# Lower tiles' experts moved into the gather loop, two images and three tiles a turn, and a bit-wise shift cut into pieces

### What is the reference?

```python
h = (x_flat @ W_gat).reshape(M, HEADS, NUM_EXPERTS)
src = jnp.concatenate([edge_index[0], loops]); dst = jnp.concatenate([edge_index[1], loops])
e = jax.nn.leaky_relu(a_src[src] + a_dst[dst], negative_slope=0.2)
ee = jnp.exp(e - e_max[dst])
alpha = ee / (denom[dst] + 1e-16)
agg = jax.ops.segment_sum(h[src] * alpha[:, :, None], dst, num_segments=M)...
topk_s, topk_i = jax.lax.top_k(scores, TOP_K)
for ei in range(NUM_EXPERTS):
    g = jnp.where(topk_i == ei, w, 0.0).sum(-1)
    hh = jax.nn.gelu(x @ W1[ei] + b1[ei], approximate=False)
    out = out + g[..., None] * (hh @ W2[ei] + b2[ei])
```

### What does the change do?

The class `Outputs` is gone and the sort gets `None` in its place. The weights are loaded at the gather loop's start. The lower tiles' experts become `low_tensor` and `low_scalar`, three tiles a turn in turns 17 to 38 (`LOW`, `TILES`). The image code moves to a class `Images`, two images a turn in turns 0 to 16 (`AT_ONCE`), in a somewhat different order on each engine; gates' groups are in turns 18 to 25 (`WEIGHED`), and their transpose goes to the unused half (`spare`) of the PSUM bank `beside`. Upper tiles' experts are three a turn in turns 39 to 60 (`HIGH`). In `Ends` the scan of turn 1 and the shift's bits go in pieces of 256 columns (`PIECE`), behind the turn's other VectorE work; the bits are in turns 38, 39 and 60 to 65; `moved` and `gap` lie in `spare` as float32, `bit` and `lag` stay in SBUF. The shift is 202 pieces of four operations in all: for the bits 0 to 6 each 18 pieces, then 17, 17, 16, 14, 10 and 2. `finish_lower`, the mixer and the sort itself are as before.

```diff
-class Outputs:
...
-    BLOCKS, GROUP, FIRST = WIDTH // P, 7, CHUNKS - 4
-    BITS = (range(0, 5), range(5, 9), range(9, SHIFT_BITS))
-    def __init__(self, nc, ctx, half, kept, x):
+    BLOCKS, GROUP, PIECE = WIDTH // P, 7, 256
+    BITS = {38: (0,), 39: (1,), 60: (2,), 61: (3, 4), 62: (5, 6), 63: (7, 8), 64: (9, 10), 65: (11, 12)}
+    def __init__(self, nc, ctx, half, kept, x, spare):
...
+        self.moved, self.gap = spare, spare
...
+        self.lag, self.bit = flow[:, 0:RUN], flow[:, RUN:RUN+self.PIECE]
...
-            go(v.tensor_tensor_scan(self.lag, self.gap, self.gap, self.lead[:, :], ALU.add, ALU.max)); settle()
-            go(v.tensor_tensor(word[:, P:WIDTH], self.lag, kept.start[:, :], ALU.mult)); settle()
-        elif k < CHUNKS - 1:
-            for b in self.BITS[k - self.FIRST]:
-                B = 1 << b
-                far, near = word[:, B:WIDTH], word[:, 0:WIDTH-B]
-                go(v.tensor_scalar(bit[:, B:WIDTH], far, b, 1, ALU.logical_shift_right, ALU.bitwise_and)); settle()
-                go(v.tensor_tensor(moved[:, B:WIDTH], far, bit[:, B:WIDTH], ALU.mult)); settle()
-                go(v.tensor_tensor(far, far, moved[:, B:WIDTH], ALU.subtract)); settle()
-                go(v.tensor_tensor(near, near, moved[:, B:WIDTH], ALU.add)); settle()
+            before = self.lead[:, :]
+            for i, a in enumerate(range(0, RUN, self.PIECE)):
+                cols, held = slice(a, min(a + self.PIECE, RUN)), self.carried[:, i%2:i%2+1]
+                gap = self.gap[:, 0:cols.stop-a]
+                go(v.tensor_scalar(gap, kept.start[:, cols], -1.0, 1.0, ALU.mult, ALU.add)); settle()
+                go(v.tensor_tensor_scan(self.lag[:, cols], gap, kept.start[:, cols], before, ALU.add, ALU.max)); settle()
+                go(v.scalar_tensor_tensor(out=word[:, P+a:P+cols.stop], in0=gap, scalar=0.0, in1=self.lag[:, cols], op0=ALU.is_equal, op1=ALU.mult))
+                go(v.tensor_copy(held, self.lag[:, cols.stop-1:cols.stop])); settle()
+                before = held
...
+    def shift(self, v, k):
+
+        word, go = self.word, self.go
+        def settle():
+            v.wait_ge(self.S["dv"], self.n)
+        for b in self.BITS[k]:
+            B = 1 << b
+            for a in range(B, WIDTH, self.PIECE):
+                size = min(self.PIECE, WIDTH - a)
+                far, near, bit, moved = word[:, a:a+size], word[:, a-B:a-B+size], self.bit[:, 0:size], self.moved[:, 0:size]
+                go(v.tensor_scalar(bit, far, b, 1, ALU.logical_shift_right, ALU.bitwise_and)); settle()
+                go(v.tensor_tensor(moved, bit, far, ALU.mult)); settle()
+                go(v.tensor_tensor(far, far, moved, ALU.subtract)); settle()
+                go(v.tensor_tensor(near, near, moved, ALU.add)); settle()
...
-        near = ps("near", [P, 512]); beside = ps("beside", [P, HEADS * COLS])[:, :]
+        near = ps("near", [P, 512]); side = ps("beside", [P, 512]); beside, spare = side[:, 0:HEADS*COLS], side[:, HEADS*COLS:512]
...
-        PLAN = ((0, 6, 1), (6, 30, 4), (30, 38, 1), (38, 62, 4), (62, CHUNKS + 1, 1))
+        PLAN = ((0, 4, 1), (4, 12, 4), (12, 18, 1), (18, 26, 4), (26, 38, 4), (38, 40, 1), (40, 60, 4), (60, CHUNKS + 1, 1))
...
+                    if isinstance(k, int) and k in ends.BITS:
+                        ends.shift(v, k)
...
-    IMAGES, GROUP, SECOND = 32, 4, 34
...
+    AT_ONCE, WEIGHED, LOW, HIGH, TILES = 2, 18, 17, 39, 3
...
+    def steps(self, k, at):
+
+        return [(k * self.AT_ONCE + j, at * self.AT_ONCE + j) for j in range(self.AT_ONCE)] if at * self.AT_ONCE < self.IMAGES + 2 else []
+    def weighs(self, at):
+
+        return self.WEIGHED <= at < self.WEIGHED + self.WEIGHINGS
+    def slots(self, first, at):
+
+        return [n for n in range(self.TILES * (at - first), self.TILES * (at - first + 1)) if 0 <= n <= TOKEN_TILES]
...
+        self.images.start_sync(sp)
+        self.weights.sync(sp, S["w"])
+        self.gates.sync(sp)
...
+        for s, a in self.steps(k, at):
+            self.images.sync(sp, s, a)
+        for n in self.slots(self.LOW, at):
+            t = n + 12 * turn
+            if n == 0:
+                sp.wait_ge(S["ag"], self.IMAGES)
+                sp.wait_ge(S["sx"], 16 * self.IMAGES)
+                sp.wait_ge(S["sn"], 16 * self.IMAGES)
+                self.load_low(sp, 0, 0)
+            need(sp, S["kept"], EXPERTS * t)
+            sp.sem_inc(S["go"], 1)
+            if n >= 1:
+                sp.dma_start(self.kept_d[t - 1], self.kept[:, (n - 1) % 2, :, :]).then_inc(S["ls%d" % ((n - 1) % 2)], 16)
+            if n + 1 < TOKEN_TILES:
+                self.load_low(sp, n + 1, turn)
...
+    def load_low(self, sp, n, turn):
+        sp.dma_start(self.ltn[:, n % 2, :], self.norm_d[n // 2 + 6 * turn, :, (n % 2) * TOK:(n % 2 + 1) * TOK]).then_inc(self.S["l%d" % (n % 2)], 16)
...
+    def low_hidden(self, pe, n, turn, e):
+
+        if e == 0:
+            pe.wait_ge(self.S["l%d" % (n % 2)], 16 * (n // 2 + 1) + 96 * turn)
         for f in range(HID):
-            last = pe.matmul(self.hid_ps[:, e % 2 * HID + f, :], self.weights.w1[:, e, f*P:(f+1)*P], self.tn[:, u, :], start=True, stop=True)
+            last = pe.matmul(self.hid_ps[:, e % 2 * HID + f, :], self.weights.w1[:, e, f*P:(f+1)*P], self.ltn[:, n % 2, :], start=True, stop=True)
+        last.then_inc(self.S["lhid"], 1)
+    def low_tensor(self, pe, n, turn):
+        S, t = self.S, n + 12 * turn
+        if n == 0:
+            self.low_hidden(pe, 0, 0, 0)
+            self.low_hidden(pe, 0, 0, 1)
+        for e in range(EXPERTS):
+            pe.wait_ge(S["lgel"], EXPERTS * t + e + 1)
+            need(pe, S["kept"], EXPERTS * t + e - 1)
+            for f in range(HID):
+                for b in range(BLKS):
+                    last = pe.matmul(self.ly_ps[:, e % 2, b*P:(b+1)*P], self.lhh[:, e % 2 * HID + f, b*P:(b+1)*P], self.weights.w2[:, e, f, :],
+                                     start=(f == 0 and b == 0), stop=(f == HID - 1 and b == BLKS - 1))
+            last.then_inc(S["ly"], 1)
+            if e + 2 < EXPERTS:
+                self.low_hidden(pe, n, turn, e + 2)
+            elif n + 1 < TOKEN_TILES:
+                self.low_hidden(pe, n + 1, turn, e + 2 - EXPERTS)
+    def low_scalar(self, act, n, turn):
+        S, t = self.S, n + 12 * turn
+        def keep(e):
+            act.wait_ge(S["ly"], EXPERTS * t + e + 1)
+            if e == 0:
+                need(act, S["ls%d" % (n % 2)], 16 * (n // 2) + 96 * turn)
+            act.activation(self.kept[:, n % 2, e, :], self.ly_ps[:, e % 2, :], ACT.Copy).then_inc(S["kept"], 1)
+        for e in range(EXPERTS):
+            act.wait_ge(S["lhid"], EXPERTS * t + e + 1)
+            need(act, S["ly"], EXPERTS * t + e - 1)
+            for f in range(HID):
+                m = e % 2 * HID + f
+                last = act.activation(self.lhh[:, m, :], self.hid_ps[:, m, :], ACT.Gelu, bias=self.weights.b1[:, e, f:f+1])
+            last.then_inc(S["lgel"], 1)
+            if e:
+                keep(e - 1)
+        keep(EXPERTS - 1)
...
-        with ExitStack() as c0:
-            sort_keys(nc, edges, keys[0], 0, flag[:, :], gathers, Outputs(nc, c0, weights, norm, kept, TOKEN_TILES))
+        if True:
+            sort_keys(nc, edges, keys[0], 0, flag[:, :], gathers, None)
```

More of the change, by code:

```diff
@@ L478, in sync @@
         sp.wait_ge(loaded, 64)
-class Outputs:
[L484 to L567, removed]
-            u()
@@ L1149, in attention @@
         wgt = sb("wgt", [P, HEADS, EXPERTS, COLS]); out = sb("out", [P, 2, COLS, ROW])
-        ends = Ends(nc, during, half, keys, x)
+        ends = Ends(nc, during, half, keys, x, spare)
         S = dict(during.enter_context(semaphores(nc, f"e{half}", "const idx mask init proc dif exp top out st0 st1 last free")))
@@ new lines, in start_sync, with start_gpsimd, sync @@
+    def start_sync(self, sp):
+        for q in range(2):
+            self.load(sp, q, q)
+    def start_gpsimd(self, pool, cleared):
+        pool.memset(self.sg1[:, :, :], 0.0).then_inc(cleared, 1)
+    def sync(self, sp, s, a, rows=None):
+        S = self.S
+        if self.there(a, 1):
+            need(sp, S["xm"], s)
+            sp.dma_start(self.mid_d[s + (self.first - 1), :, :], self.xm).then_inc(S["sx"], 16)
+            if a + 1 < self.count:
+                self.load(sp, s + 1, (a + 1) % 2)
+        if self.there(a, 2):
+            need(sp, S["tn"], s - 1)
+            sp.dma_start(self.norm_d[s + (self.first - 2), :, :], self.tn).then_inc(S["sn"], 16)
+            if rows: rows(sp, s - 2)
@@ L1686, in tensor @@
             last.then_inc(S["c1"], 1)
[L1687 to L1698 removed]
+        u()
@@ L1701, in tensor @@
             last.then_inc(S["c2"], 1)
[L1702 to L1703 removed]
+        u()
+        if self.there(a, 2):
+            need(pe, S["n3"], s - 1)
+            self.turned(pe, self.ln2, self.xt2, S["u3"])
+        u()
+        if self.there(a, 2):
+            need(pe, S["tn"], s - 1)
```

(15 more changed lines are left out.)

508 lines of the change are left out of this document (270 added, 238 removed).

### What does the profiler show before the change?

One profiled execution on the slowest core, in us unless ns is written; L12 is line 12 of the kernel. 1 busy time (PEld: TensorE's weight loads), 2 busy tenths in 40 slices (PEclk: granted clock), 3 DMA queues, 4 the chain that ended last, 5 costly groups with the idle time before them and its releaser, 6 DMA issues. The chain is left out here.

```text
span 7675.6 us, 52721 instructions
## 1 busy us (share of the span) xinstructions
PE 3257.4 (42%) x14261; PEld 2079.3 (27%) x14323; DVE 3611.6 (47%) x7154; ACT 2039.1 (27%) x3964; POOL 4694.2 (61%) x4751
## 2 busy tenths in 40 slices
PE   7869799931121221212212043443434434332079
PEld 4647566620111111111111021111111112110067
DVE  6869989962333333333333332322323323263367
ACT  6845445411212212222122121211212112110022
POOL 4520000027777777777777777777777777787572
PEclk9979999965555555555555576676766767665589
DMA  3422122211111211112111132222222222221267
GB/s 122 133 100 96 69 76 76 77 54 32 39 43 35 47 35 39 43 35 47 35 39 41 27 87 57 70 66 56 80 57 70 66 56 80 56 54 30 93 213 250
DMA packets 311577, 533.62 MB, mean 70 GB/s; under 512 B 126349, under 2 KB 202940, under 8 KB 286108
## 3 DMA queue, kind: packets, MB, share of 16 engines
q1 hardware_dynamic: 163428, 471.31, 17.4%
q0 software_dynamic: 147904, 59.58, 7.6%
HBM read 299.94 MB, written 230.45 MB: 69 GB/s over the span
## 5 line engine op out<-in xcount | busy, mean ns | idle before, releaser
L1194 POOL DMA_INDIRECT e_got<-rows,e_index x4352 | 4184.1, 961 | 1326.1 <-issue 1326.1
L1264 DVE TENSOR_TENSOR e_adv<-e_got,e_near 128x256 f32<-128x256 f32 x68 | 53.7, 790 | 2441.9 <-DMA e_got<-rows,e_index 2337.0
L1850 PE MATMUL ex_banks<-ex_shared,w_w 128*128 128x512 f32 x1024 | 555.6, 670 | 1395.4 <-ACT ex_shared L1865 1391.1
L1666 PE MATMUL ex_banks<-n_ident,ex_shared 128*128 128x128 f32 x1024 | 222.8, 390 | 1984.1 <-ACT ex_shared L1785 1820.5
L1211 ACT ACTIVATE e_index<-p_both 128x64 int32 (+1 forms) x68 | 17.3, 256 | 2750.5 <-DMA e_got<-rows,e_index 2750.5
L1666 PEld LDWEIGHTS ex_banks<-n_ident,ex_shared 128*128 128x128 f32 x1024 | 181.2, 203 | 2016.6 <-ACT ex_shared L1785 1841.1
L1850 PEld LDWEIGHTS ex_banks<-ex_shared,w_w 128*128 128x128 f32 x1024 | 217.4, 217 | 1696.4 <-ACT ex_shared L1865 1417.0
L1833 PE MATMUL ex_banks<-ex_shared,w_w 128*128 128x512 f32 x1024 | 547.1, 662 | 179.8 <-DMA ex_shared<-norm 179.6
L544 PEld LDWEIGHTS o_y_ps<-w_w,o_hh 128*128 128x128 f32 x4096 | 537.5, 192 | 257.5 <-issue 236.2
L707 POOL DMA_DIRECT2D keys<-s_upper x1 | 0.6, 587 | 958.7 <-DVEq L832 958.7
L544 PE MATMUL o_y_ps<-w_w,o_hh 128*128 128x128 f32 x4096 | 542.4, 276 | 16.8 <-ACT o_hh L564 16.8
(11 more groups left out here) (404 smaller groups left out, 6185.0 us busy)
## 6 DMA issues: line engine op xcount, KB each, us to landing
e_got<-rows,e_index POOLq DMA_INDIRECT x4352
kept<-o_kept SPq DMA_DIRECT2D x64, 1024.0 KB, 4.4
ex_shared<-gate SPq DMA_DIRECT2D x64, 1024.0 KB, 6.6
c_kept<-kept SPq DMA_DIRECT2D x55, 1024.0 KB, 8.1
sums<-e_out SPq DMA_DIRECT2D x68, 768.0 KB, 3.5
m_xin<-in_x_dram SPq DMA_DIRECT2D x32, 512.0 KB, 4.9
mid<-m_xm SPq DMA_DIRECT2D x32, 512.0 KB, 2.9
norm<-m_tn SPq DMA_DIRECT2D x32, 512.0 KB, 4.9
```

Of the source, the lines that this page charges most:

```text
L1194: pool.indirect_dma_start(got[:, at % 2, c, :], None, rows_d, bass.IndirectOffsetOnAxis(ap=index[:, at % 2, c:c+1], axis=0)).then_inc(S["g ...
L1666: last = pe.transpose(out[:, b*P:(b+1)*P], src[:, b*P:(b+1)*P], self.n.ident[:, :])
L1850: last = pe.matmul(self.y_ps, self.weights.w2[:, e, f, :], self.hh[:, e % 2 * HID + f, :], start=(f == 0), stop=(f == HID - 1))
```

### What were the times without the change?

| | |
|---|---|
| median of 3 runs | 7687.27 us (7681.72 to 7688.77) |
| profiled execution | 7677.34 us, span 7675.6 us |
| busy, share of the span | TensorE 3257.4 us (42%), VectorE 3611.6 us (47%), ScalarE 2039.1 us (27%), GpSimd 4694.2 us (61%) |
| TensorE's mean granted clock | 0.692 of full speed |

### What was expected?

VectorE was taken to set the sort, and GpSimd's 4352 gathers of 1.266 us the gather loop. Terms of −22.9, −65.1 and +12.5 sum to −75.5, from 7687.3 to 7612 us; range 7575 to 7645.

### Did it help?

New time over old: 0.9885, so faster.

The changed kernel took 7599.5 us (median of 4 runs, 7586.6 to 7601.0) beside 7684.5 of the kernel before: a ratio of 0.9885, 95% interval 0.9868 to 0.9903. That is 85 us less; forecast were 75.5 less, and 7612 us. On another chip the same two took 7596.4 and 7676.2 (0.9898, 0.9881 to 0.9914).

A forecast was written before the change was run, and what follows sets the result against it.

The forecast's parts named there:

- Term 1, the sort: Sort of the edges' keys: without experts queued ahead, sixteen crossings of 8.04 us instead of 151.5 in sum, −22.9 us.
- Term 2, the held gathers: Gather loop: the excess of gathers under whole-row shift operations (54.2) and the scan and product (10.9) goes, −65.1 us.
- Term 3, the pieces: Gather loop's shift: about 254 gathers beside the 202 pieces lose 0.05 us each, +12.5 us.
- The loop in sum: Gather loop, terms 2 and 3 together: some 53 us shorter.
- The turns: Gather loop: the work moved into turns of 64 gathers fits into 80 us a turn or the slack, costing nothing.
- The slack of 64 us: Gather loop: VectorE may fall 64 us behind before a gather waits; n turns of x us cost n(x − 80) − 64.
- pieces as bad as whole rows: Rival 1, shift in the gather loop: pieces hold gathers as whole rows did, 162 us, 7761 us in all; chance 0.05.
- the sort giving nothing: Rival 3, sort: cold engines are as slow at the crossings as queued ones, 7635 us; chance 0.04.
- the turns overrunning: Rival 2, gather loop: two-image turns overrun, at 90 us 96 us more, 7708; chance 0.04, small overruns (7625 to 7670) 0.06.
- that only the bit's operation holds: Rival 4, shift: only the bit's operation ever held gathers, so 10.3 us saved there, 7656 us; chance 0.02.
- a releaser other than "issue" at the gather: Sign in the changed profile at L1194 that the forecast is wrong: an overrun, turns 0 to 16 first.

The follow-up runs named there:

- the stores-only kernel: The kernel before, its sort without the lower experts' loads, products, gelus and copies, the 64 stores writing a constant: 7649.3 us, 0.9964 of the kernel before.

### Why the prediction held, step by step

- *Term 1, the sort: −22.9 forecast, −28.1 in the crossings and −30.9 up to the first gather.* The mechanism was right (the stores-only kernel shows it), the size too small. I priced all sixteen at 8.04, the longest of the cold ones; measured they are 6.6 to 8.3, 7.7 in the mean, because 32 transposes that begin after a rest took 5.4 us (mean granted clock 0.73 from 983.6 to 989.1 us) as well as 6.4 (0.57).
- *Term 2, the held gathers: −65.1 forecast.* The old form in the new kernel costs 61 us of gathers and about 57 of time by the two ratios (0.9973 and 0.9898 of 7676). All of it came back. The picture behind it, a GpSimd "slowed to half its pace for as long as such an operation lasts", was wrong: a gather waits for what is left of the product in progress and then runs at its pace. The excess was read from the windows, so the size didn't depend on the picture.
- *Term 3, the pieces: +12.5 forecast, 4.9 us measured*, 0.3 to 0.9 in each of the eight shift turns. I had taken 0.05 us a gather between two rows; it was 0.018 for the 270 gathers beside operations. I read those two rows by length, and that was wrong: L1268 had 0.28 us left when its gather began (0.16 lost), while L1532 had begun only 0.02 us ahead of its gather, which shows nothing about short operations. That the term came out small is in part luck.
- *Not priced, the gates:* the gathers beside the eight groups went from 4.2 us of excess to 11.2, with the same operations of the same length. They only fall otherwise; before the change, then after it:

```profile
3081.03 0.94 POOL L1194 DMA_INDIRECT e_got<-rows,e_index  x1 [0.30 <-issue]
3081.16 0.69 DVE L1512 TENSOR_TENSOR ex_cen<-agg,ex_con 128x512 f32<-128x512 f32 x1 [0.33 <-DVE agg L1765]
```

```profile
3171.08 0.69 DVE L1437 TENSOR_TENSOR ex_cen<-agg,ex_con 128x512 f32<-128x512 f32 x1 [0.39 <-DVE e_out L1212]
...
3171.35 1.24 POOL L1116 DMA_INDIRECT e_got<-rows,e_index  x1 [0.30 <-issue]
```

- *The loop in sum:* −52.6 forecast, −54.8 measured. It is that near because the 7.6 us too much in term 3 and the gates' 7.0 cancel, which is luck.
- *The turns:* 69.5 forecast for two images, 66 measured; 77 to 86 for gates and three lower tiles, 75.5; 70 for three upper tiles, 61; one overrun of 21 us, 24. The slack of 64 us and its formula passed with three images: 10 × 15.6 − 64 = 92 by the formula, 93 measured.
- *Rivals:* pieces as bad as whole rows, wrong by a factor of over thirty (162 us against 4.9); the sort giving nothing and the turns overrunning, refuted as above; that only the bit's operation holds, refuted by the product's own gather of 2.22 us; that operation's own part in holding gathers on, as told above, was about 5 of the 54 us.
- *What I said would show it:* a releaser other than "issue" at the gather as the sign of an overrun would have shown nothing; the idle time's sum is the sign.
